# A layer of delta-rule attention and experts: last join as substitution, block turns on VectorE, key rows from memory, bias in bf16, attention moved in its slots

**Profile.** One profiled execution on the slowest core, in us unless ns is written; L12 is line 12 of the kernel. 1 busy time (PEld: TensorE's weight loads), 2 busy tenths in 40 slices (PEclk: granted clock), 3 DMA queues, 4 the chain that ended last, 5 costly groups with the idle time before them and its releaser, 6 DMA issues.

```text
span 565.3 us, 13673 instructions
## 1 busy us (share of the span) xinstructions
PE 513.6 (91%) x5115; PEld 400.5 (71%) x5115; DVE 419.6 (74%) x1191; ACT 424.2 (75%) x787; POOL 205.9 (36%) x496
## 2 busy tenths in 40 slices
PE   6967978997999899998999799989999899989996
PEld 5857965785688567875788578866787578756775
DVE  5766577788786968777776878686877786778675
ACT  1575549877786689677976798668967797679894
POOL 6028320287048800882068503880088100000000
PEclk8798797999999999999999999999999999999999
DMA  7810000100020001000020002000100000000000
GB/s 220 240 47 1 11 0 1 43 2 1 10 63 1 2 12 43 20 3 10 6 57 1 10 3 63 1 3 10 43 20 2 11 1 20 2 1 2 20 1 20
DMA packets 25201, 14.53 MB, mean 26 GB/s; under 512 B 9608, under 2 KB 23216, under 8 KB 25136
## 3 DMA queue, kind: packets, MB, share of 16 engines
q1 hardware_dynamic: 24784, 13.52, 9.2%
q10 hardware_dynamic: 352, 0.15, 0.1%
HBM read 10.65 MB, written 3.02 MB: 24 GB/s over the span
## 4 chain that ended last, share of the span: by engine, by line
PE 72%; DVE 15%; ACT 7%; issue 4%; DMA 1%; DVEq 0%; ACTq 0%
PE bank L1433 23%; PE bank L1420 22%; DVE hp L1077 6%; PE bank L1300 3%; ACT hp L618 3%; ACT w1f L614 2%; PE bank L1320 2%; PE bank L1338 2%; PE bank L1410 2%; PE bank L1241 1%; PE bank L1214 1%; PE bank L1341 1%; PE bank L1259 1%; PE bank L1322 1%; PE bank L1330 1%
## 5 line engine op out<-in xcount | busy, mean ns | idle before, releaser
L1077 DVE TENSOR_TENSOR hp<-w1f,hp 128x512 f16<-128x512 f32 x256 | 179.0, 699 | 90.1 <-ACT hp L618 89.4
L1420 PEld LDWEIGHTS bank<-w2p,hp 128*128 128x128 f16 x3072 | 192.4, 98 | 71.3 <-issue 10.7
L614 ACT ACTIVATE w1f<-bank,b1s 128x512 f32<-128x512 f32 x256 | 177.6, 694 | 66.1 <-PE bank L1433 59.9
L1420 PE MATMUL bank<-w2p,hp 128*128 128x128 f16 x3072 | 213.5, 219 | 8.1 <-DVE x_all L1058 8.1
L1433 PE MATMUL bank<-xp,w1p 128*128 128x512 f16 x768 | 209.6, 382 | 5.2 <-ACT hp L618 5.1
L618 ACT ACTIVATE hp<-bank,b1s 128x512 f16<-128x512 f32 x256 | 177.0, 691 | 0.0
L1433 PEld LDWEIGHTS bank<-xp,w1p 128*128 128x128 f16 x768 | 67.8, 98 | 43.4 <-ACT hp L618 6.5
L437 POOL TENSOR_TENSOR Yb<-Yb,Yt 128x120 f32<-128x120 f32 (+14 forms) x210 | 85.0, 405 | 16.5
L1058 DVE SCALAR_TENSOR_TENSOR x_all<-bank,gates,x_all 128x128 f32<-128x128 f32 x256 | 87.5, 344 | 3.5 <-PE bank L1420 1.8
L435 POOL TENSOR_TENSOR Yt<-Zb,Yb 128x120 f32<-128x120 f32 (+14 forms) x210 | 83.1, 396 | 16.5
L409 POOL TENSOR_TENSOR x_all<-Qs,x_all 128x512 f32<-128x512 f32 x6 | 7.7, 1282 | 158.2 <-ACT Qs L516 158.2
(11 more groups left out here) (210 smaller groups left out, 574.5 us busy)
## 6 DMA issues: line engine op xcount, KB each, us to landing
Zb<-lt_blocks SPq DMA_DIRECT2D x7, 512.0 KB, 4.4
x_all<-in_L_attn_out_dram SPq DMA_DIRECT2D x4, 512.0 KB, 5.6
w1f<-in_L_ffn_W_dram SPq DMA_DIRECT2D x1, 2048.0 KB, 10.7
w2f<-in_L_ffn_W_dram SPq DMA_DIRECT2D x8, 256.0 KB, 6.9
out_dram<-x_all SPq DMA_DIRECT2D x8, 256.0 KB, 2.3
lt_blocks<-LT SPq DMA_DIRECT2D x28, 16.0 KB, 1.5
x_blocks<-Yb SPq DMA_DIRECT2D x7, 64.0 KB, 1.5
XTD<-x_blocks SPq DMA_DIRECT2D x28, 16.0 KB, 1.7
```

Source lines behind the costliest of these rows:

```text
L614: act.activation(hf[u % 2], bank[UP[u % 2]][:, :], ACT.Relu, bias=b1s[:, e, c:c + 1], scale=H_SCALE).then_inc(m["hf"], 1)
L1077: dve.tensor_tensor(hp[e % 2][:, 1, c, :], hf[u % 2], hp[e % 2][:, 0, c, :], ALU.subtract).then_inc(m["hlo"], 1)
L1420: ins = pe.matmul(tl(DOWN[e % 2])[:, i, :], hp[e % 2][:, a, c, i * P:(i + 1) * P], w2p[:, w, e, c, :], start=(c == 0 and j == 0), stop=(c ...
```

**Timings so far.**

| what | before |
|---|---|
| time, median of three runs | 564.6 us |
| the profiled execution's own time | 566.99 us |
| its span in the trace | 565.3 us |
| TensorE (PE) busy | 513.6 us, 91% |
| VectorE (DVE) busy | 419.6 us, 74% |
| ScalarE (ACT) busy | 424.2 us, 75% |
| GpSimd (POOL) busy | 205.9 us, 36% |
| granted TensorE clock, 0 to 50 us | 0.86 |
| granted TensorE clock, 50 to 95 us | 0.81 |
| granted TensorE clock, 95 to 500 us | 1.00 |

**Task.**

```python
def layer(x):
    x = x + attn(layernorm(x))
    return x + ffn(layernorm(x))

def attn(x):                                  # per sequence, C rows to a chunk
    rk = x / norm(x);  wk = rk shifted by one row (first row zero)
    v = x @ W_write.T;  beta = sigmoid(x @ W_beta.T)
    log_decay = -exp(A_log) * softplus(x @ W_alpha.T + dt_bias);  cum = cumsum(log_decay)
    L = tril(exp(cum[:, None] - cum[None, :]))
    M = tril(-(wk * beta) @ wk.T * L, -1)
    A = inverse(eye - M)                      # unit lower triangular
    intra = tril(rk @ wk.T * L, -1)
    for each chunk:
        v_new = A @ (v * beta) - A @ (wk * beta * exp(cum)) @ S
        o = (rk * exp(cum)) @ S + intra @ v_new
        S = exp(cum[-1]) * S + (wk * exp(cum[-1] - cum)).T @ v_new
    return x + o @ W_read.T

def ffn(x):
    p = softmax(x @ Wr + br);  keep = the largest whose running sum stays under 0.8, and the first
    return sum over e of (p * keep)[e] * (relu(x @ W1[e] + b1[e]) @ W2[e] + b2[e])
```

**Change tried.** The second join no longer builds the whole inverse: with the 64-row blocks turned (`X5`), the kernel computes the upper half of the answer (`va`, `top`), subtracts what it gives the lower half (`lv`, `R2`), and multiplies again (`vn`). Turns of 32 x 32 blocks are done by VectorE's `transpose`. The normalized key rows are stored to memory in the prologue and read back shifted by one row, in place of a transpose on TensorE. The bias `b2` and the gates are cut into three bf16 parts in a stack of 96 rows. The front half runs one slot earlier, and the back half begins at unit 0. The last expert's four tiles go to four banks, and are gathered and stored one by one. The prologue has the same turns, another order of its steps, and more products that only keep TensorE at work.

```diff
-        PREP_AT = {19: (0,), 20: (1,), 21: (2,), 22: (3,), 23: (4,), 24: (5,), 26: (6,), 27: (7,), 28: (8,), 29: (9,), 30: (10,)}
+        PREP_AT = {14: (0,), 16: (1,), 17: (2,), 18: (3,), 19: (4,), 21: (5,), 23: (6,), 24: (7,), 25: (8,), 26: (9,), 27: (10,)}
...
-        BIASES = {12: (22,), 14: (24,), 16: (26,)}
-        ROUTER_AT = {0: (11, 12), 1: (13,), 2: (14,), 3: (15,), 5: (16,), 6: (17,), 7: (18, 19), 8: (20, 21), **BIASES}
+        ROUTER_AT = {0: (11, 12), 1: (13,), 2: (14,), 3: (15,), 4: (16,), 5: (17,), 6: (18, 19), 7: (20, 21), 8: (27,), 9: (28,),
+                     10: (22,), 11: (24,), 12: (26,)}
...
-        FRONT = dict(keys=0, gq=2, d=3, v=4)
-        BACK = dict(ws=6, q=7, x0=8, t5=10, xc5=11, t6=13, xc6=14, vn=16, so=17, x1=18)
+        KEYS = 7
+        FRONT = dict(gq=16, d=18, v=22, lt=21, intra=27)
+        FRONT_SECOND = dict(gq=25, d=27, v=29, lt=30, intra=31)
+        BACK = dict(ws=0, q=1, x0=0, t5=2, c5=4, va=6, lv=8, vn=10, o=12, sn=13, s=15)
...
+        def slot_of(g):
+
+            front = [(FRONT, group(g + 3))] if group(g + 3) else []
+            if g == 0:
+                front = [(FRONT_FIRST, group(2)), (FRONT_SECOND, group(3))]
+            return group(g), group(g + 1), front, group(g + 2), group(g - 1)
...
+            def keep_rows(n, h):
+
+                sp.wait_ge(rk_made[h], nth(n))
+                sp.dma_start(rk_hbm[TILES * h:TILES * h + TILES, n * P:n * P + P, :].rearrange("t p d -> p t d"), rk[h][:, :, :]).then_inc(
+                    att[h]["rows_out"], 16)
+
+            def bring_rows(n, h):
+
+                sp.wait_ge(att[h]["rows_out"], 16 * N)
+                sp.wait_ge(att[h]["SN_ps"], nth(n - 1))
+                sp.dma_start(wkt[h][:, :, :], rk_hbm[TILES * h:TILES * h + TILES, n * P - 1:n * P + P - 1, :].rearrange("t p d -> p t d")
+                             ).then_inc(att[h]["rows_in"], 16)
...
+            def att_rows(n, h):
+
+                act.wait_ge(att[h]["rows_in"], 16 * n)
+                scaled(wkt, wkt[h], "tail", n, h).then_inc(att[h]["wkt"], 1)
...
-            def att_x0(n, h, bk):
-                act.wait_ge(att[h]["X0_ps"], nth(n))
-                act.activation(X[h][:, :, :], tl(bk[2]), ACT.Copy).then_inc(att[h]["X0"], 1)
...
+            def att_top(n, h, bk):
+
+                act.wait_ge(att[h]["VA_ps"], later(n, h))
+                act.activation(top[LO, :, :], tl(bk[0])[LO, :, :], ACT.Copy).then_inc(att[h]["top"], 1)
...
-            pieces(0, 1)
-            att_xt(0, 0, ATT_FIRST[0], 1)
-            pieces(2, 3)
+            pieces(0, 1, 2, 3, 4, 5)
             for h in range(H):
                 read_keys(1, h)
-            pieces(4)
-            att_xt(0, 0, ATT_FIRST[0], 2)
...
+            def att_turned(n, h, k):
+
+                dve.wait_ge(att[h]["X"], k)
+                dve.transpose(flat(XT[h]), flat(X[h])).then_inc(att[h]["XT"], 1)
+
+            def att_x0(n, h):
+
+                dve.wait_ge(xtd, landed(n, h))
+                dve.transpose(flat(X[h]), flat(XTD)).then_inc(att[h]["X0"], 1)
...
+            def att_x5(n, h, bk):
+
+                dve.wait_ge(att[h]["C5_ps"], later(n, h))
+                dve.tensor_tensor(XT[h][:, :, :], tl(bk[1]), XTD[:, :, :], ALU.add).then_inc(att[h]["X5"], 1)
+
+            def att_r2(n, h, bk, r):
+
+                dve.wait_ge(att[h]["LV_ps"], later(n, h))
+                dve.scalar_tensor_tensor(r[h][HI, :, :], tl(bk[2])[HI, :, :], -1.0, r[h][HI, :, :], ALU.mult,
+                                         ALU.add).then_inc(att[h]["R2"], 1)
...
+            def att_va(n, h, bk, r):
+
+                pe.wait_ge(att[h]["X5"], later(n, h))
+                pe.wait_ge(att[h]["Qs"], nth(n))
+                pe.wait_ge(att[h]["V"], nth(n))
                 for i in range(TILES):
                     ins = pe.matmul(tl(bk[0])[:, i, :], XT[h][:, i, :], r[h][:, i, :], start=True, stop=True)
...
+            def att_lv(n, h, bk):
+
+                pe.wait_ge(att[h]["top"], later(n, h))
+                for i in range(TILES):
+                    ins = pe.matmul(tl(bk[2])[:, i, :], LT[h][LO, i, :], top[LO, i, :], start=True, stop=True)
+                ins.then_inc(att[h]["LV_ps"], 1)
...
-                    pe.wait_ge(m["gate"], done(n, h))
+                    pe.wait_ge(m["gx"], done(n, h))
                     for i in range(TILES):
-                        ins = pe.transpose(bank[PREP][0:E, i * P:(i + 1) * P], gate[h][:, i, :], ident[:, :])
+                        ins = pe.matmul(bank[PREP][0:STACK, i * P:(i + 1) * P], gx[:, i, :], ident_b[:, :], start=True, stop=True)
...
-                        ins = pe.matmul(tl(PREP)[:, i, :], gT[h][:, i, :], b2_sb[:, :], start=True, stop=True)
+                        ins = pe.matmul(tl(PREP)[:, i, :], gT[h][:, i, :], b2p[:, :], start=True, stop=True)
...
-                        ins = pe.matmul(tl(DOWN[e % 2])[:, i, :], hp[e % 2][:, a, c, i * P:(i + 1) * P],
+                        ins = pe.matmul(dn(n, h, e, i), hp[e % 2][:, a, c, i * P:(i + 1) * P],
...
+                if k < 4:
+                    spin(2)
```

More of the change, by code:

```diff
@@ L38 @@
 PIECES = 4
+PARTS = 3
+STACK = 32 * PARTS
 ALU = mybir.AluOpType
@@ L224, in nth, with later @@
             return n * per + (k + 1)
[L226 to L234, removed]
+        def later(n, h):
+            return n + (0 if h == 0 else 1)
         def landed(n, h):
@@ L601, in prep_at, with slot @@
                     act.wait_ge(m["gT_ps"], done(n, h))
-                    act.activation(gT[h][:, :, :], bank[PREP][0:E, :].rearrange("p (t c) -> p t c", t=TILES),
+                    act.activation(gT[h][:, :, :], bank[PREP][0:STACK, :].rearrange("p (t c) -> p t c", t=TILES),
                                    ACT.Copy).then_inc(m["gT"], 1)
-            def slot(moe, back, front, before):
+            def slot(moe, back, front, rows, before):
                 n, h = moe
@@ L627, in slot @@
                         back_at(u, BACK if before else BACK_FIRST, *back)
-                    if front:
-                        front_at(u, FRONT if before else FRONT_FIRST, *front)
+                    for at, group in front:
+                        front_at(u, at, *group)
+                    if u == KEYS and rows:
+                        att_rows(*rows)
                     for stage in (ROUTER_AT if before else ROUTER_FIRST).get(u, ()):
@@ L692, in _ @@
             act.wait_ge(small_scaled, 2)
[L693 to L699, removed]
+            for g in range(N * H):
+                slot(*slot_of(g))
         @block.vector
@@ L1061, in gather, with slot @@
                     ins.then_inc(m["acc"], 1)
-            def slot(moe, back, front, before):
+                elif (n, h, e) == LAST:
+                    ins.then_inc(m["last_acc"], 1)
+            def slot(moe, back, front, rows, before):
                 n, h = moe
@@ L1161, in _ @@
                 att_x(0, 0, ATT_FIRST[0], k)
+                if k < SOLVED:
+                    att_turned(0, 0, k)
                 between(k, 1)
+            read_keys(3, 1)
+            weight_scales()
+            weight_small()
+            att_x1(0, 0, ATT_FIRST[0], first=True)
             split_low(0)
             gates_in(1)
-            split_low(1)
-            att_x1(0, 0, ATT_FIRST[0], first=True)
             for u in range(5):
@@ L1170, in _ @@
             prep_at(6, 0, 0)
-            att_s(0, 0, ATT_FIRST[0])
+            att_s(0, 0, ATT_FIRST[0][1])
+            split_low(1)
             dve.nop().then_inc(m["hlo"], 2)
             dve.nop().then_inc(m["acc"], 2)
-            slot((0, 0), (0, 1), (1, 0), None)
-            for n in range(N - 2):
-                slot((n, 1), (n + 1, 0), (n + 1, 1), (n, 0))
-                slot((n + 1, 0), (n + 1, 1), (n + 2, 0), (n, 1))
-            slot((N - 2, 1), (N - 1, 0), (N - 1, 1), (N - 2, 0))
-            slot((N - 1, 0), (N - 1, 1), None, (N - 2, 1))
-            slot((N - 1, 1), None, None, (N - 1, 0))
+            for g in range(N * H):
+                slot(*slot_of(g))
             for q in range(UNITS - GATHER_LAG, UNITS):
@@ L1323, in att_xc, with att_t5 @@
                 ins.then_inc(a["XC_ps"] if k < LEVELS - 1 else a["last_ps"], 1)
-            def att_vn(n, h, bk, first=False):
-                a = att[h]
-                pe.wait_ge(a["A"], nth(n))
-                r = V if first else R
+            def att_t5(n, h, bk):
+                pe.wait_ge(att[h]["X0"], 1 + n if h == 0 else later(n, h))
+                for i in range(TILES):
+                    ins = pe.matmul(tl(bk[2])[:, i, :], LT[h][:, i, :], X[h][:, i, :], start=True, stop=True)
+                ins.then_inc(att[h]["T5_ps"], 1)
@@ new lines, in att_c5 @@
+            def att_c5(n, h, bk):
+                pe.wait_ge(att[h]["T5"], later(n, h))
+                pe.wait_ge(att[h]["R"], nth(n))
+                for i in range(TILES):
```

(62 more changed lines are left out.)

344 lines of the change are left out of this document (189 added, 155 removed).

**Forecast.** The prediction took TensorE to set the time in mid-run; 564.6 us less 25 in seven slots, 1 in the eighth and 2 in the prologue gave about 537 us, range 526 to 549.

**Effect.** Change in run time: -3.0%.

The changed kernel takes 548.1 us (median of four runs, 547.5 to 548.5) against 564.6 us before. The ratio is 0.970, with a 95% interval of 0.9685 to 0.9719: 16.5 us less.

What follows compares the result with a forecast made beforehand.

Steps and rivals of the forecast that it cites:

- The path: Mid-run slots: TensorE, busy 54.73 of 58 us, sets the time; its savings come off nearly one for one unless others fill.
- What leaves TensorE: Seven slots with a back half: three groups of transposes, 1.8 us, and 1.2 us from the bias product and gate transpose.
- 1.3 us off the sum for overlap: Each of seven slots: neighbouring groups overlap, so 3.6 us were counted instead of 4.9, 25 us in all.
- The wait of 1.9 us for the normalized rows: In the slots: most of TensorE's 1.9 us wait goes, with the back half first and two units before the rows' use.
- The bias in bf16: In the slots: four bf16 products and a bf16 gate transpose replace the 1.2 us fp32 bias product, saving 1.2 us.
- VectorE would stay near 45 us a slot: In the slots: VectorE loses two products, gains a turn, a correction and gate pieces; near 45 us of 54, over 80%.
- The strongest way to the other side: Slots: crowding delays low halves TensorE needs by over 5 us each, plus key-row waits from memory: 572 us; slower 0.03.
- The prologue would give 2 us: Prologue: ScalarE's 3.08 us row scaling leaves the chain, but VectorE gets the turns and key rows add waits: 2 us counted.
- the eighth: The eighth slot, beside the seven with a back half: 1 us counted.

**Why the prediction held, and why it was 11 us too low.**

The forecast was 537 us in a range of 526 to 549, and faster with a chance of 0.95. The kernel took 548.1 us instead of 564.6, just inside the range. A slot is one of the eight stretches of 32 units behind the prologue, and a unit does a quarter of an expert; slots 2 to 4, the steady ones, are the same length to within 0.4 us, and "a steady slot" is their mean. The direction and the mechanism (less work on the busiest engine) held; the size did not. The main cause of the 16.5 us is TensorE's work in the slots, 449.7 us before and 434.4 us after between the first up product and the end, of which 3.3 us came back as idle time, so that the slots give 12.1 us between the two traces; the rest is the prologue. The main reason that it was not 27 us is that VectorE holds TensorE up in two places of the steady slot: with both of them lightened (two of the three bf16 pieces of the gates, which the bias product needs, left out, and the four operations that write the normalized rows spread over three units) the kernel took 541.7 us, 6.4 of the missing 11 us.

That the time lies inside the range is in part luck. The prologue was counted at 2 us and gave at least 4.4, with the help of products that only keep TensorE at work and that the forecast did not count; with the 2 us alone the time would be about 550.5 us or more (an estimate from these two numbers), and without those products it was 554.8 us.

**The path: TensorE sets the slot, and its savings come off nearly one for one. Half right.** In slot 6, in which GpSimd does next to nothing, TensorE's work fell by 1.90 us and the slot by 2.06 us; and with the bias product back in fp32 its work there grew by 1.0 us and the slot by 0.82 us. In slots 2 to 4 its work fell by 2.0 us a slot and the slot by 0.54 us on average, as its idle time grew from 3.3 to 4.7 us. The condition was in the forecast ("as long as the other two do not fill up"), but it failed in another way: VectorE is busy 49.2 of 61.0 us, so it is not full, and still it is behind in two units.

**What leaves TensorE: 3.0 us a slot by the busy time of the groups, and 1.3 us off the sum for overlap. It was 2.0 us, about right.** The busy time of a group includes the ends of products that overlap the next group. A group of four turns, 0.6 us in the trace's list of groups, adds 0.44 us to its unit (1.76 against 1.32 us in the trace of before), and the bf16 groups that were put at 0.3 us show 0.4 us each. The bias was put at 1.2 us and is 0.97, by the run that put it back in fp32; the rest was put at 1.8 us and is 1.0, which no run takes apart. If the 1.3 us for overlap are taken off this work, the forecast had 1.7 us. So the miss of a steady slot is in the waits.

**The wait of 1.9 us for the normalized rows would mostly go. This is the step that failed most: it changed its name.** The wait for the rows fell from 11.9 to 0.9 us between 95 and 500 us, but the wait of the down product for the gather (VectorE's addition of that product to the output) grew from 6.3 to 18.5 us. The rows are the same VectorE work, 1.2 us in one unit, and the gather stands behind it in VectorE's order. With the four row operations spread over three units, and no work changed, the wait there fell from 1.67 to 0.79 us and the kernel took 545.2 us.

**The bias in bf16 would save 1.2 us a slot. It saved nothing in sum.** The pieces that it needs are four operations on VectorE of 0.38 to 0.51 us in unit 10, and TensorE waits 0.96 us for them. With the bias product put back in fp32 the kernel took 546.3 us, not more, and the slots together 474.8 instead of 474.5 us; with only the first piece made it took 544.2 us.

**VectorE would stay near 45 us a slot. In whole slots it went from 46.8 to 49.2 us, and beside GpSimd it hurts.** Most of the growth is the four pieces, 1.75 us. GpSimd's work of a slot now begins 13.0 us into slot 3 instead of 17.3 us, and the last five steps of the router 14.9 instead of 16.7 us. So all five stand beside GpSimd, where before three of them had been done when it began, and the pieces stand beside GpSimd's solve. Those nine small operations take 4.3 us in a slot where GpSimd works beside them and 1.8 us where it does not. Which edit of the change moved GpSimd's start is not shown by a run. With the solve cut to its first step, all else equal, the four operations that make the pieces took 0.85 instead of 1.75 us, the changed kernel 539.7 us and its steady slot 59.46 instead of 60.80 us; the same cut in the kernel before changed the steady slot by 0.07 us. In all the cut gave the changed kernel 8.4 us and the kernel before 2.3 us, so about 6 us of the missing 11 are what GpSimd's solve costs in the new order and not in the old. That contains most of what leaving out two of the three pieces gives, so the two are not to be added. The lump of the row operations is not GpSimd's: in slot 6, without it, the gather behind them is still waited for 1.50 us.

**The strongest way to the other side, that this crowding delays the low halves by over 5 us a slot and gives 572 us.** The crowding came, but TensorE waited for the gather and the gate pieces: no wait for a low half is in its list between 95 and 500 us. It cost 1.5 us of extra idle time in a steady slot. The waits for key rows from memory, its second half, do not appear in that list either.

**The prologue would give 2 us. It gave more, by a cause that was not counted.** In the two traces it ends 7.2 us earlier; if the 2.4 us by which the traced execution of before was above its median lie there, it is 4.8 us. The forecast spoke of ScalarE's row scaling leaving the chain. That is one condition: with the new order and the filler products (products that only keep TensorE at work) the granted clock stays at 1.00 from 30 to 60 us. Without the filler it is 0.83 there, a group of eight products takes 2.07 instead of 1.16 us, and the kernel took 554.8 us. With the filler alone in the old order it took 562.9 us, 1.6 us less than the kernel before beside it, since there TensorE still stands 2.28 us for ScalarE and the clock still falls to 0.73. So the prologue's gain is that of order and filler together. The new order alone seems to give nothing there: without the filler the kernel gained about 10 us, and its slots in the trace already give 13.2. This is argued and not shown, as three of its four runs were 3.7 us slower than the one with a trace.

**A gain that the forecast did not count.** The front half that left slot 5 (4.1 us shorter) went to slot 0, which got 0.9 us shorter all the same. These two slots give 5.0 of the 12.1 us, with 4.3 us less of TensorE's work, where two steady ones give 1.1. In slot 0 TensorE had been idle for 9.95 us and is now for 8.16. No run moves the front half alone, so how much of the 5.0 us is the move's stays open.

The sum again, from the traces: the seven slots with a back half gave 10.4 us where 25 were counted, the eighth 1.7 where 1 was, the prologue 7.2 where 2 were. For a steady slot: forecast -3.6 us; measured -2.0 of TensorE's work and +1.5 of idle time. The pieces of the idle time that were tried alone are 1.0 us (gate pieces) and 0.6 us (row operations), 1.45 us together. The 3.0 us of idle time that are left with both, about as much as before, were not tried.

**What to carry to other kernels.**

When work leaves the busiest engine by way of a second one, read what stands in the second engine's order ahead of what the first one needs next: here lightening two lumps of 1.2 and 1.8 us gave 0.6 and 1.0 us a slot, although that engine is idle a fifth of the time. Before an engine's work is moved in time, look at what it will run beside, on GpSimd above all. And a short chain of dependent products may need filler to keep the clock: it was worth 6.6 us where the chain had no longer stop, and 1.6 us where a stop of 2.28 us stayed in it.

**What was not expected of the hardware.**

Small VectorE operations between tiles in SBUF mostly take about twice as long and more while GpSimd's tensor operations run. The cast of the gates to 128x96 bf16 took 0.20 us in the slots without GpSimd and 0.45 us beside it; a 128x32 maximum took 0.19 and up to 0.92 us, the latter beside a 1.07 us operation of GpSimd. In slots 1 to 5 of the changed kernel eight of the nine small operations of the router and the gates end 0.04 to 0.11 us after the end of a GpSimd operation that ran beside them; the ninth, which begins 0.05 us before one ends, keeps its 0.18 us. The gather, which reads PSUM, took 0.34 us in either case, and the long low half 703 ns in the middle window against 688 ns in slot 6 of the kernel before. The Trainium skill, "SBUF — State Buffer", section "Who interferes with whom", says that VectorE and GpSimd share a port pair as a lock for the whole instruction, and that VectorE instructions with two SBUF inputs, and casts in a two-port mode, contend. The small operations here agree with it (0.19 to 0.92 us beside a GpSimd operation of 1.07 us, and their ends with GpSimd's). The low half, which has two SBUF inputs as well, is hardly longer; beside it GpSimd's operations are, 0.97 and 0.75 us where those around them took 0.37 to 0.44. That the engine which began first holds up the other would fit both sides, as the low halves began before these two and the small operations after the ones that they ended with; but no run here tries it.

VectorE's turn of a 128x512 fp32 tile in blocks of 32 took 702 ns, the same as its other passes over such a tile, so the turn cost a VectorE pass in exchange for 0.44 us of TensorE and a ScalarE copy of 0.6 us.
